# Cross attention: the split of the first weight group on ScalarE and VectorE, in 18 pieces, in place of GpSimd

### What does this kernel compute?

```python
x = x + xattn(layernorm(x), ctx_512, ...)   # stage A: queries, then cross attention
x = x + attn(layernorm(x), ...)             # stage B: slot attention, 16 heads in 4 groups of 4
x = x + ffn(layernorm(x), ...)              # stage C: experts

def attn(hidden, Wq, Wk, Wv, Wg, Ws, Wo, g_norm_weight):
    q, k, v, s = (to_heads(hidden @ W) for W in (Wq, Wk, Wv, Ws))
    ...
    o = o * rsqrt(mean(o * o) + EPS) * g_norm_weight
    o = o * (g * sigmoid(g))                # g = hidden @ Wg
    return o.reshape(b, t, VALUE_DIM) @ Wo
```

### What does the change do?

GpSimd no longer scales Wo and splits group 0. The 4608 columns are cut in 18 pieces of 256. ScalarE writes the high half of piece n at the end of its step t = 5 + n, and VectorE the low half in its step t = 6 + n, right after the peak. The pieces of Wo take the scale (half the norm weight) as an operand of these two instructions. VectorE forms that half before its first step, for which it waits for the load of the norm weight, now on a semaphore of its own.

```diff
--- before.py
+++ after.py
@@ -424,7 +424,7 @@
         weights = [sb(f"weights{n}", [P, 2, LC * LN]) for n in range(NW)]
         weights_t = [sb(f"weights_t{n}", [LN, 2, LC, NJ, P]) for n in range(2)]
         rows = sb("rows", [P, D])
-        norm_w = sb("norm_w", [DV, 1])
+        norm_w, half_norm = sb("norm_w", [DV, 1]), sb("half_norm", [DV, 1])
         context = [sb(f"context{n}", [P, NP, BT, S]) for n in range(2)]
 
         score_ps = [ps(f"score_ps{n}", [P, 2, 512]) for n in range(2)]
@@ -434,8 +434,8 @@
 
         names = ("padded", "keys_turned", "keys_high_ready", "keys_low_ready", "scored", "peak_ready", "weighed", "inverted", "scaled",
                  "weights_turned", "weights_t0_ready", "weights_t1_ready", "summed", "context_ready", "projected", "added", "stats_done",
-                 "others_loaded", "wo_scaled", "moments_ready", "eps_added", "rstd_done", "rows_ready", "rows_turned", "rows_high_ready",
-                 "rows_low_ready", "cost_ready", "bias_ready", "cleared", "part_high_ready", "direct_ready", "swapped", "keys_ready")
+                 "others_loaded", "moments_ready", "eps_added", "rstd_done", "rows_ready", "rows_turned", "rows_high_ready",
+                 "rows_low_ready", "cost_ready", "bias_ready", "cleared", "norm_loaded", "half_norm_ready", "piece_high_ready", "direct_ready", "swapped", "keys_ready")
         group_loaded = [sem(f"a_group_loaded{n}") for n in range(2)]
         s = {n: sem(f"a_{n}") for n in names}
         block = ctx.enter_context(nc.Block())
@@ -447,11 +447,23 @@
 
         turn_at = {20: 0, 24: 1, 30: 2}
 
-        everything = 16 * (2 + len(EXPERT_SMALL) + len(EXPERT_SPREAD))
+        PIECE = 256
+        wo_from = part_of_columns("wo")
+        pieces = range(GROUP_COLUMNS // PIECE)
+        first_piece_at = 5
+
+        def piece_at(t):
+
+            return t - first_piece_at if t - first_piece_at in pieces else None
+
+        def columns_of(ap, n):
+            return ap[:, n * PIECE:(n + 1) * PIECE]
+
+        everything = 16 * (1 + len(EXPERT_SMALL) + len(EXPERT_SPREAD))
 
         @block.sync
         def _(sp):
-            sp.dma_start(norm_w[:, :], w["norm_w"].rearrange("(v o) -> v o", o=1)).then_inc(s["others_loaded"], 16)
+            sp.dma_start(norm_w[:, :], w["norm_w"].rearrange("(v o) -> v o", o=1)).then_inc(s["norm_loaded"], 16)
             sp.dma_start(mask[:, :], w["mask"]).then_inc(s["others_loaded"], 16)
             for n in range(2):
                 if n == 1:
@@ -470,6 +482,7 @@
                         to = rows if name == "core_b" else e_sb[name]
                         sp.dma_start(to[:, :], w[name].partition_broadcast(P)).then_inc(s["others_loaded"], 16)
             sp.wait_ge(s["others_loaded"], everything)
+            sp.wait_ge(group_loaded[0], 16)
             sp.wait_ge(group_loaded[1], 16)
 
         @block.tensor
@@ -571,6 +584,14 @@
                     act.wait_ge(s["summed"], b + 1)
                     until(act, s["projected"], b // BT - 1)
                     act.activation(context[b // BT % 2][:, :, b % BT, :], context_ps[:, 0:NJ * P].rearrange("p (a s) -> p a s", s=S), ACT.Copy).then_inc(s["context_ready"], 1)
+                n = piece_at(t)
+                if n is not None:
+                    if n == 0:
+                        act.wait_ge(group_loaded[0], 16)
+                    if n * PIECE == wo_from:
+                        act.wait_ge(s["half_norm_ready"], 1)
+                    scale = half_norm[:, 0:1] if n * PIECE >= wo_from else 1.0
+                    act.activation(columns_of(split[0], n), columns_of(staging[0], n), ACT.Copy, scale=scale).then_inc(s["piece_high_ready"], 1)
             over_units(step)
 
         @block.gpsimd
@@ -578,16 +599,7 @@
             for n in range(B // KB - EARLY):
                 rotate_keys(pool, s, raw, turning, rotation, keys, (EARLY + n) * KB, n)
 
-            pool.wait_ge(group_loaded[0], 16)
             pool.wait_ge(s["others_loaded"], everything)
-            wo = part_of(staging[0], "wo")
-            pool.tensor_scalar(wo, wo, norm_w[:, 0:1], 0.5, ALU.mult, ALU.mult).then_inc(s["wo_scaled"], 1)
-            pool.wait_ge(s["wo_scaled"], 1)
-            for n, part in enumerate(PARTS):
-                high, low = (part_of(half, part) for half in split)
-                pool.tensor_copy(high, part_of(staging[0], part)).then_inc(s["part_high_ready"], 1)
-                pool.wait_ge(s["part_high_ready"], n + 1)
-                pool.tensor_tensor(low, part_of(staging[0], part), high.bitcast(F32), ALU.subtract)
 
             pool.tensor_tensor(e_sb["up_b"][:, :], e_sb["up_b"][:, :], rows[:, :], ALU.add).then_inc(s["bias_ready"], 1)
 
@@ -617,6 +629,9 @@
             for n in range(NW):
                 last = dve.memset(weights[n][:, :, L:LC * LN], 0.0)
             last.then_inc(s["padded"], 1)
+            dve.wait_ge(s["norm_loaded"], 16)
+            dve.tensor_scalar(half_norm[:, :], norm_w[:, :], 0.5, None, ALU.mult).then_inc(s["half_norm_ready"], 1)
+            dve.wait_ge(s["half_norm_ready"], 1)
 
             def step(t, at):
                 if at(3):
@@ -624,6 +639,14 @@
                     dve.wait_ge(s["scored"], u + 1)
                     until(dve, s["weighed"], u - NW + 1)
                     dve.tensor_reduce(peak[:, u % NW, :], score_ps[u % 2][:, :, 0:L], X, ALU.max, negate=True).then_inc(s["peak_ready"], 1)
+                n = piece_at(t - 1)
+                if n is not None:
+                    dve.wait_ge(s["piece_high_ready"], n + 1)
+                    low, whole, high = columns_of(split[1], n), columns_of(staging[0], n), columns_of(split[0], n).bitcast(F32)
+                    if n * PIECE >= wo_from:
+                        dve.scalar_tensor_tensor(low, whole, half_norm[:, 0:1], high, ALU.mult, ALU.subtract)
+                    else:
+                        dve.tensor_tensor(low, whole, high, ALU.subtract)
                 if at(0):
                     b, j, u = at(0)
                     dve.wait_ge(s["weights_turned"], u + 1)
@@ -677,6 +700,10 @@
 
 
 PARTS, GROUP_COLUMNS = group_parts()
+
+
+def part_of_columns(name):
+    return PARTS[name][0]
 
 
 def part_of(ap, name):
```

### What did one profiled run look like?

How to read it: one execution, slowest core, us unless ns; L and a number is a source line. 1 busy time by engine, 2 the same in 40 slices (tenths; PEclk the granted TensorE clock), 3 DMA queues, 4 the chain that set the end, 5 groups by cost and what they waited for, 6 DMA issues and landing times. The chain is left out here.

```text
span 457.6 us, 8145 instructions; the slowest of 8 cores (450.7 to 457.6 us)
## 1 busy us (share of the span) xinstructions
PE 411.7 (90%) x2853; PEld 314.5 (69%) x2853; DVE 292.0 (64%) x642; ACT 214.0 (47%) x590; POOL 167.8 (37%) x168
## 2 busy tenths in 40 slices
PE   1899989859799989978999999999999986979996
PEld 1554434337566766746888988899999875647985
DVE  4257865838975868652467778777777777625242
ACT  3244334435544746442456555556555553416442
POOL 1176787651940020001355464455444443120000
PEclk9999999976959999999999999999999999989999
DMA  7944100019100000002200230040003000000001
GB/s 203 289 135 153 35 2 1 0 59 331 56 3 1 0 1 3 1 0 101 106 1 2 64 145 1 2 155 14 1 0 124 0 2 0 1 1 1 1 1 46
DMA packets 6155, 23.41 MB, mean 51 GB/s; under 512 B 2031, under 2 KB 3748, under 8 KB 5092
## 3 DMA queue, kind: packets, MB, share of 16 engines
q1 hardware_dynamic: 5828, 22.82, 14.6%
q10 hardware_dynamic: 288, 0.08, 0.1%
HBM read 22.37 MB, written 0.52 MB: 50 GB/s over the span
## 5 line engine op out<-in xcount | busy, mean ns | idle before, releaser
L825 POOL TENSOR_TENSOR group_low<-staging,group_high 128x512 fp32r<-128x512 f32 (+1 forms) x18 | 33.2, 1861 | 37.5 <-ACT group_high L1093 37.5
L510 PE MATMUL a_weight_ps<-ident,a_weights 128*86 128x128 f32 x192 | 31.0, 305 | 3.9 <-DVE a_weights_t L631 3.9
L300 PE MATMUL q_big_ps<-q_q_full,staging 128*96 128x512 f32 x64 | 30.8, 603 | 2.8 <-ACT q_q_full L212 1.5
L379 DVE TENSOR_TENSOR q_straight<-q_big_ps,q_crossed 96x512 f32<-96x512 f32 x32 | 20.5, 680 | 19.6 <-POOL q_crossed L250 19.5
L566 ACT ACTIVATE a_weights<-a_score_ps,a_peak 128x257 f32<-128x257 f32 x64 | 29.6, 469 | 6.9 <-DVE a_peak L626 6.7
L70 PE MATMUL s_vg_ps<-group_low,rows_high 128*128 128x512 f32 x64 | 28.0, 438 | 1.9 <-ACT s_values L1059 1.8
L250 POOL TENSOR_TENSOR q_crossed<-q_crossed,sin_q 96x1024 f32<-96x1024 f32 x10 | 23.6, 2360 | 16.6 <-ACT q_crossed L222 16.6
L510 PEld LDWEIGHTS a_weight_ps<-ident,a_weights 128*86 128x86 f32 x192 | 21.8, 134 | 10.4 <-issue 8.4
L626 DVE TENSOR_REDUCE a_peak<-a_score_ps 128x2 f32<-128x514 f32 x32 | 21.9, 686 | 10.8 <-PE a_score_ps L499 10.8
L1024 ACT ACTIVATE s_prob<-s_ok 128x256 f32<-128x256 f32 x16 | 6.7, 418 | 47.1 <-DVE s_ok L1154 47.1
L643 DVE TENSOR_SCALAR a_weights<-a_weights,a_inverse 128x257 f32<-128x257 f32 x64 | 27.9, 477 | 1.1
(11 more groups left out here) (253 smaller groups left out, 1194.1 us busy)
## 6 DMA issues: line engine op xcount, KB each, us to landing
staging<-in_slot_w SPq DMA_DIRECT2D x4, 2304.0 KB, 11.2
staging<-in_wq SPq DMA_DIRECT2D x4, 512.0 KB, 7.1
fold_w<-in_xwo_t SPq DMA_DIRECT2D x1, 2048.0 KB, 8.0
staging<-in_ffn_a SPq DMA_DIRECT2D x1, 1856.0 KB, 8.2
staging<-in_wkq SPq DMA_DIRECT2D x4, 384.0 KB, 6.8
staging<-in_ffn_b SPq DMA_DIRECT2D x1, 1344.0 KB, 6.4
staging<-in_ctx SPq DMA_DIRECT2D x2, 576.0 KB, 13.5
fold_w<-in_fold SPq DMA_DIRECT2D x1, 1024.0 KB, 11.1
```

The lines of the kernel that those rows point to most:

```text
L300: last = pe.matmul(big_ps[h % 2][0:QC, c, :], wkq_raw[k % 2][:, j, c * QC:(c + 1) * QC], q_full[h % 2][:, :], start=True, stop=True)
L510: last = pe.transpose(weight_ps[0:LN, e, c * P:(c + 1) * P], weights[u % NW][:, e, c * LN:(c + 1) * LN], ident[:, :])
L825: pool.tensor_tensor(low, part_of(staging[m % 2], part), high.bitcast(F32), ALU.subtract).then_inc(low_ready[part], 1)
```

### How fast was the old version?

| what | value |
| --- | --- |
| time, median of 3 runs | 459.62 us (457.82 to 461.7) |
| time of the profiled execution | 459.59 us |
| its span on core 0, the slowest | 457.6 us, mean granted clock 0.966 |
| the other cores | 450.7 us (core 3, clock 0.985) to 456.4 us (core 5, 0.974) |
| busy over the span: PE, DVE, ACT, POOL | 411.7, 292.0, 214.0, 167.8 us |
| GpSimd's split of group 0 | from 112.14 to 129.8 us |
| first projection of cross attention on PE (L535, at t = 10) | 139.87 us |

### Faster or slower?

The edit saved 0.65% of the run time.

The changed kernel takes 456.28 us in the median of 12 runs, the kernel before beside it 459.11 us. The ratio is 0.9935, with a 95% interval of 0.9914 to 0.9957: 3.0 us less, 2.0 to 3.9 us. Ratios leave out the executions in which the cores of one die show a lower granted clock and the time is some per cent longer, as one of these 12 did; medians hold them. The profiled execution took 456.17 us, with spans of 449.0 to 454.1 us and a mean granted clock of 0.977 to 0.985; core 1 is the slowest.

What follows compares the result with a forecast made beforehand. Cross attention was taken as bound by VectorE beside GpSimd's split and by TensorE where the clock is full. Terms -1.4 - 4.5 + 0.9 + 0.2 = -4.8 us gave 454.8 us, between 449 and 461.

Steps and rivals of the forecast that it cites:

- four terms: Direct gain -1.4 us, clock -4.5 us, pieces +0.9 us, wait for the norm weight +0.2 us; sum -4.8 us.
- the class that had 0.40: The outcome of a time within 1% of the kernel before, given a chance of 0.40.
- the two gains: In cross attention: 1.4 us from scalings no longer beside GpSimd's split, and 4.5 us from the recovered clock.
- Where the bound lies: Cross attention: VectorE bounds 112 to 130.6 us, beside GpSimd's split; TensorE bounds it where the clock is full.
- The direct gain: Cross attention, 112 to 130.6 us: without GpSimd's split, units fall from 3.10 to 2.86 us each, saving 1.4 us.
- The clock: Two stretches to 150 us, clock at 0.83 and 0.81: 4.5 of 6.9 us shortfall taken as recovered.
- The pieces: 18 pieces, some 125 to 176 us, fit idle time of VectorE and ScalarE; 0.05 us a unit, 0.9 us cost.
- The wait for the norm weight: At the start of cross attention, VectorE's wait for the norm weight was allowed 0.2 us.

### Why was the prediction right on the way and the range, and wrong on its terms?

Main cause of the 3.0 us: GpSimd's split no longer stretches VectorE's scalings. A scaling of 128x257 took 1006 ns beside the split and takes 352 ns without it. The ten units of cross attention around the split (from the fifth to the fifteenth peak, VectorE's first instruction on a unit) took 32.57 us before and take 28.75 now on two cores whose clock was full in both; in the mean of the cores, with the clock, they went from 35.26 to 29.19 us. When the same GpSimd instructions were put back beside the changed kernel, writing where nobody reads, the scalings returned to 1066 ns, VectorE was busy 18.13 of 18.6 us, the clock fell on all 8 cores, and the kernel took 467.38 us in the median (463.39 at the least).

The forecast was 4.8 us less, from four terms, with "faster by over 1%" as the likeliest outcome (0.47); 0.65% came, in the class that had 0.40. All four terms were off. That the two gains came to 5.9 us in the forecast and to 6.1 us in the ten units is luck: one was too small by what the other was too large.

- **Where the bound lies.** The prediction said that VectorE bounds cross attention beside the split and TensorE elsewhere. That was right: from 120 to 135 us on those two cores, VectorE was busy 14.86 of 15 us and TensorE 11.31; after the change it is 11.70 and 14.32. The Trainium skill (SBUF — State Buffer, Who interferes with whom) says that VectorE and GpSimd share a pair of SBUF ports, held for a whole instruction, and that VectorE is caught by it in two-port modes, which a scaling can enter, and in operations with two SBUF inputs while GpSimd reads. The traces agree: without and with GpSimd at work beside it, a scaling takes 352 and 1066 ns, a subtraction of two SBUF operands 0.42 and 1.71 us, and the peak out of PSUM 688 and 682 ns.
- **The direct gain was mis-sized.** Forecast -1.4 us, measured -3.8 us at one clock, with the first five of VectorE's pieces already in it. The step that failed is the pace to which the units fall back: 2.86 us a unit was read from 150 to 190 us, a stretch that also holds projections and transposes of rows. Units alone go at 2.4 us: the fifth to the ninth peak, ahead of the pieces, took 9.57 us on core 1 of the changed kernel. From the 3.10 us a unit beside the split, six units at 2.4 save 4.2 us, and 2.4 of the 6.4 us that the prediction put down as mere idle time of VectorE were time of cross attention. Part of the saving is lost again where the first projection stands, between the fourteenth and the fifteenth peak: 6.97 us on core 1 of the changed kernel, 5.78 on core 6 of the kernel before.
- **The clock was over-sized.** Forecast -4.5 us; over the ten units it gave -2.2 us in the mean of the cores. Between 110 and 145 us the clock had fallen a second time on seven of eight cores, which took 1.2 to 5.0 us longer than the eighth, 2.7 us in the mean of all; none falls a second time there now. The forecast was read from core 0, the one that lost 5.0 us. And after the change three cores take 1.0 to 1.5 us longer in the same units than the other five, as their first fall, which the kernel before has too, lasts longer. Why one core in eight was spared the second fall before, although VectorE was busy 14.86 of 15 us there beside the split, is not shown.
- **The pieces were under-sized.** Forecast 0.9 us for all 18; those behind the fifteenth peak (up to the twenty-eighth) alone cost 1.4 us, and the five ahead of it 0.3. With no split at all the stretch behind it takes 36.78 us, with the pieces 38.20, and with VectorE's piece moved behind its copy of the transposed weights 37.66. So 0.5 us is the place ahead of the copy, which the prediction feared would cost some 6 us and a fall of the clock; neither came. The other 0.9 us stays wherever VectorE's piece stands; how much of it is ScalarE's was not tried. The idle time that a mean shows for VectorE (0.85 us a unit) is not all free: on one core TensorE waited 1.7 us in this stretch for the rows that VectorE makes for slot attention with the piece behind the copy, and 0.9 us without any piece.
- **The wait for the norm weight was the worst estimate.** VectorE waits for the load of the norm weight at the head of cross attention. Forecast 0.2 us; it holds VectorE's first low half of the keys for 1.1 us more in the mean, 2 us on some cores, and the slowest core sets the time. With the wait and its instruction moved into the loop the kernel took 454.46 us, a ratio of 0.9886 to the kernel before in place of 0.9935: some 2 us less. Cross attention was 1.3 us shorter in the mean of the cores, and 2.3 us on its slowest core, than in the changed kernel.
- **Behind the stage.** In the two profiled executions cross attention is 3.6 us shorter in the mean of the cores and begins 0.26 us earlier, but the span is only 2.0 us shorter. So 1.9 us was lost behind it, where both kernels run the same instructions; the forecast had no term for this. 1.7 us of it is slot attention: up to the first ScalarE instruction of the experts it took 202.9 to 203.0 us on three cores and 199.3 to 199.7 on the other five, and the three saw the clock fall near 385 and again near 405 us. In the profiles of five other kernels (the kernel before and the four variants), 39 of 40 cores show 198.0 to 199.8 us and one 202.3. It was not tried what sets these late falls, and whether the change has a part in them stays open.

### What carries over to other kernels?

Before work is moved from GpSimd to a busier engine, look at what VectorE's SBUF-only instructions take beside it: if the same shape takes 1006 ns there and 352 ns elsewhere, GpSimd's "free" time is paid by VectorE. Read the pace that a bound engine would fall back to from a stretch that holds the same work and nothing else. And never let a new small load stand ahead of an in-order engine's first instruction: a wait of one to three microseconds at the head of a stage was worth some 2 us of 456.

### What did the runs show of the hardware?

VectorE's instructions beside GpSimd did not slow evenly: one of 128x256 with two SBUF operands took 1.71 us in place of 0.42, and the reads of PSUM did not change at all (682 and 688 ns). A GpSimd memset, which reads nothing, held the scalings too: where two memsets of 128x4608 were put at the head of the stage, on three cores the first scaling began 0.9 to 1.05 us before the second memset ended and took 1.05 to 1.2 us, for 0.35 without GpSimd. The load of the 128x1 norm weight, 0.5 KB and the first that the stage issues, landed 1.9 to 5.4 us after its issue, depending on the core and the run; with VectorE's wait for it at the start, the first low half of the keys began 2.05 to 5.57 us after VectorE's first memset.
